# Attention loop of a fused perceiver layer: a value/output weight chunk in another PSUM bank, weight sums moved to later iterations, two engine orders changed

## The chip, the cores and the metric

One core of a Trainium2 chip runs the whole layer in one launch. The metric is device time in microseconds (us), the median of three runs. The engines are called as in the profile: PE (TensorE, matmuls), PEld (its weight loads), DVE (VectorE), ACT (ScalarE), POOL (GpSimd) and SP (SyncE, which only issues DMAs here).

## The reference, cut to what matters

Tokens `x` are 16 batches of 64, so 1024 rows of 512, handled as 8 tiles (`NT`) of 128 rows; one tile is a pair of batches. Each batch has a context of 512 rows of 512.

```
h  = layernorm(x)
q, k, v = h Wq', ctx Wk', ctx Wv'
s  = q k' / sqrt(512);  keep the 32 largest of each row;  p = softmax(s)
x1 = x + (p v) Wo' + bias
x2 = x1 + wave_attention(layernorm(x1))          # k, v, q, gate products, a long convolution, Wout
x3 = x2 + gelu(layernorm(x2) T(W1)' + b1) T(W2)' + b2
T(W) = round(W / mean|W|) clipped to -1..1       # needs the sum of |W| over all of W1 and of W2
```

## The kernel before

There is no tile framework: each engine has its program written out in order, and semaphores tie the engines together. An engine's instructions run in the order in which its program lists them, so an instruction that waits holds up all that are listed behind it.

Wq and Wk are folded into one matrix ahead of the loop (`m1`), and Wv and Wo into another (`wvo`, four chunks d = 0 to 3 by `wvo_step`, line 1379). Most products are split into a high and a low part (`three`, lines 1265 to 1267: three matmuls for one). A high part is copied out of PSUM by ACT, the low part is PSUM minus the high part, by DVE.

The attention loop has eight iterations i, one for each tile. PE in iteration i: `chunk(i, 0..2)` turns the context, `join(i-2)` turns the weighted context of an earlier tile (`amsb`), `chunk(i, 3)`, `ln2_turn(i-3)` turns the second layernorm of tile i-3, `score(i, 0)`, `score(i, 1)`, `project(i-2)` multiplies with `wvo`, `turn_prob(i-1)` turns the probabilities, `score(i, 2)`, `score(i, 3)`, `weigh(i-1)` multiplies probabilities with the context. All turns are line 1272 except the context's (line 1441).

DVE in iteration i: `block_part(i, 0)` (32x32 block turns of part of the context), the four rounds of `top8(i-1, ..)` that find the 32 largest scores, with `amt_lo_part(i-2)` after the third, `kept_part(i-1)`, `rinv_part`, `block_part(i, 1)`, `xt_lo_part` (the low part of the turned layernorm of tile i-3), `add_att(i-2)` (adds the projected attention to the residual), and `ln2_stats(i-2)` (its mean and variance). POOL makes a reciprocal root and a shift of these statistics (`rstd`). ACT in iteration i: `am_part(i-2)` copies the weighted context out of PSUM, `mt_part` copies the turned context, `amt_hi_part`, `xt_part`, `at_part(i-1)` copies the turned probabilities, `ln2_apply(i-2)` waits for POOL and normalizes, `scores_part(i)` copies the scores, `keep_exp(i)` takes the exponential.

The sums of |W1| and |W2| come from eight passes over 1 MB each (`wabs`, counted by `abs_ok`). Five are made early. The last three (k = 5, 6, 7) go through one buffer, `wab_late`: `late_load(k)` issues its DMA from ACT's queue, `late_abs(k)` sums it on ACT. `totals` (PE, line 1362) and `scales` (DVE, lines 1020 to 1023) turn the sums into two scale factors.

PSUM has eight banks. Bank 4 holds `wvo` chunks 0 and 3, then the turned probabilities and most turned layernorms, so `turn_prob` waits for what was there before. Bank 6 holds `project` and `totals`, bank 7 `join`.

Behind the loop comes a drain that ends tiles 6 and 7, mixed with the first products of the next stage (`k_product`, `v_product`, eight tiles each), whose results DVE takes out of PSUM (`k_raw`, `v_raw`).

Of the kernel before, what the change touches and what calls it, by code (L numbers as in the profile page):

```python
# [23 lines left out]
NT = B * T // P  # L24
DC = D // P
# [15 lines left out]
def perceiver_kernel(nc, x, ctx, wq, wk, wv, woT, bo, wgT, bg, freq, damp, phase, coup, woutT, bout, w1T, w2T, b2,  # L41
                     small, out):
    st = ExitStack()
    with st:
# [250 lines left out]

        def wvo_bank(d):

            return bank[(4, 5, 6, 4)[d]]

        def ctx_bank(j):  # L300

# [220 lines left out]
        def _(act):  # L522
# [75 lines left out]
            def split_hi(n, hi, a, b):  # L598

                act.wait_ge(wg_in[n], 16)  # L600
                act.activation(hi[:, a:b, :], wg_tile(n)[:, a:b, :], ACT.Copy).then_inc(wg_hi_ok[n], b - a)
# [27 lines left out]
            def at_part(p):  # L629

                act.wait_ge(prob_turned, p + 1)
                if p:
                    act.wait_ge(am_ps, p)
                act.activation(at[:, :, :, :], bank[4][:, :].rearrange("p (c b n) -> p b c n", c=SC, b=2),
                               ACT.Copy).then_inc(at_ok, 1)
# [23 lines left out]
            def late_load(k):  # L659

                if k == 5:
                    act.wait_ge(xbias_ok, 1)
                    act.wait_ge(qbias_ok, 1)
                else:
                    act.wait_ge(abs_ok, k)
                act.dma_start(w_place(k, wab_late[:, :]), w_chunk(k)).then_inc(late_in, 16)

            def late_abs(k):

                act.wait_ge(late_in, 16 * (k - 4))  # L670
                act.activation(wab_late[:, :], wab_late[:, :], ACT.Abs, accum_out=wabs[:, k:k + 1]).then_inc(abs_ok, 1)

            late_load(5)
            for i in range(NT):
                if i == 1:
                    wvo_hi_part(2)
                if i >= 2:
                    am_part(i - 2)
                mt_part(i, 0)
                mt_part(i, 1)  # L680
                if i >= 2:
                    amt_hi_part(i - 2)
                if i >= 3:
                    xt_part(NT + i - 3, i - 3, ln2_bank(i - 3))
                mt_part(i, 2)
                mt_part(i, 3)
                if i == 0:
                    abs_part(3)
                    abs_part(4)
                    act.wait_ge(abs_ok, 5)  # L690
                    wvo_hi_part(0)
                if i == 1:
                    wvo_hi_part(3)
                if i == NT - 1:
                    split_hi(0, wk_hi, 0, DC)
                if i >= 1:
                    at_part(i - 1)
                if i >= 2:
                    ln2_apply(i - 2)
                scores_part(i)  # L700
                keep_exp(i)
                if i == 0:
                    wvo_hi_part(1)
                if i < 3:
                    late_abs(5 + i)
                if i < 2:
                    late_load(6 + i)

            am_part(6)
            xt_part(NT + 5, 5, ln2_bank(5))  # L710
# [112 lines left out]
        def _(dve):  # L823
# [23 lines left out]
            def xt_lo_part(n, t, src):  # L847

                dve.wait_ge(xt_hi_ok, n + 1)
                dve.tensor_tensor(xt_lo[:, :, token(t)], src[:, :].rearrange("p (c n) -> p c n", c=DC),  # L850
                                  f(xt_hi[:, :, token(t)]), ALU.subtract).then_inc(xt_lo_ok, 1)
# [245 lines left out]
            for i in range(NT):  # L1097
                block_part(i, 0)
                if i == 0:
                    block_part(0, 1)  # L1100
                    wvo_lo_part(0)
                    continue
                top8(i - 1, 0)
                top8(i - 1, 1)
                if i == 1:
                    wvo_lo_part(1)
                    wvo_lo_part(2)
                if i == 3:
                    scales()
                top8(i - 1, 2)  # L1110
                if i >= 2:
                    amt_lo_part(i - 2)
                top8(i - 1, 3)
                kept_part(i - 1)
                rinv_part(i - 1)
                block_part(i, 1)
                if i >= 3:
                    xt_lo_part(NT + i - 3, i - 3, ln2_bank(i - 3))
                if i == 1:
                    wvo_lo_part(3)  # L1120
                    lag_parts()
                if i >= 2:
                    add_att(i - 2)
                    ln2_stats(i - 2)
                if i == NT - 1:
                    split_lo(0, wk_lo, wk_hi)
# [9 lines left out]
            split_lo(1, wv_lo, wv_hi)  # L1136
            dve.wait_ge(am_ps, NT)
            split_lo(2, wgq_lo, wgq_hi)
            add_att(6)
            amt_lo_part(7)  # L1140
            ln2_stats(6)
            add_att(7)
            ln2_stats(7)
# [118 lines left out]
        def _(pe):  # L1262
# [95 lines left out]
            def totals():  # L1358

                pe.wait_ge(abs_ok, 2 * DC)  # L1360
                pe.wait_ge(x1_ok, 1)
                pe.matmul(bank[6][:, 0:2 * DC], ones[:, :].to_broadcast([P, P]), wabs[:, :], start=True,
                          stop=True).then_inc(abssum_ps, 1)

            def wvo_step(d, vs):

                if vs[0] == 0:
                    if d == 0:
                        pe.wait_ge(wo_in, 16)
                        pe.wait_ge(wv_in, 16)  # L1370
                        pe.wait_ge(norm_ok, 1)
                    elif d == 1:
                        pe.wait_ge(mt_ok, DC)
                    elif d == 2:
                        pe.wait_ge(mix_ok, 1)
                    else:
                        pe.wait_ge(wvo_lo_ok, 1)
                for v in vs:
                    ins = pe.matmul(wvo_bank(d)[:, :], wvraw[:, v, token(d)], woraw[:, v, :], start=(v == 0),  # L1379
                                    stop=(v == DC - 1))  # L1380
                if vs[-1] == DC - 1:
                    ins.then_inc(wvo_ps, 1)
# [93 lines left out]
            def join(pair):  # L1476

                pe.wait_ge(am_ok, pair + 1)
                if pair:
                    pe.wait_ge(amt_lo_ok, pair)  # L1480
                else:
                    pe.wait_ge(xbias_ok, 1)
                turn(bank[7], amsb).then_inc(amt_ps, 1)

            def project(pair):

                pe.wait_ge(amt_lo_ok, pair + 1)
                if pair == 0:
                    pe.wait_ge(wvo_lo_ok, DC)
                else:  # L1490
                    pe.wait_ge(x1_ok, pair)
                if pair == 1:
                    pe.wait_ge(scale_ok, 1)
                for d in range(DC):
                    ins = three(bank[6][:, :], amt_hi[:, token(d)], amt_lo[:, token(d)], wvo_hi[:, d, :],
                                wvo_lo[:, d, :], d == 0, d == DC - 1)
                ins.then_inc(att_ps, 1)

            def turn_prob(pair):

                pe.wait_ge(kept_ok, pair + 1)
                if pair:
                    pe.wait_ge(at_ok, pair)
                else:
                    pe.wait_ge(wvo_lo_ok, DC)
                if pair >= 2:
                    pe.wait_ge(xt_lo_ok, NT + min(pair - 1, 5))
                turn(bank[4], prob).then_inc(prob_turned, 1)
# [15 lines left out]
            for i in range(NT):  # L1524
                chunk(i, 0)
                chunk(i, 1)
                chunk(i, 2)
                if i >= 2:
                    join(i - 2)
                chunk(i, 3)  # L1530
                if i >= 3:
                    ln2_turn(i - 3)
                if i == 3:
                    totals()
                score(i, 0)
                score(i, 1)
                if i >= 2:
                    project(i - 2)
                if i == 0:
                    wvo_step(0, whole)  # L1540
                if i == 1:
                    wvo_step(3, whole)
                    lag_turn()
                if i >= 1:
                    turn_prob(i - 1)
                score(i, 2)
                score(i, 3)
                if i >= 1:
                    weigh(i - 1)
                if i == 0:  # L1550
                    wvo_step(1, whole)
                    wvo_step(2, whole)
# [10 lines left out]
            join(7)  # L1563
            v_product(0, (2, 3))
            project(7)
            v_product(1, whole)
            ln2_turn(6)
            ln2_turn(7)
            for t in range(2, NT):
                k_product(t, whole)  # L1570
                v_product(t, whole)

# [164 lines left out]
```

## Time and profile before

| | |
|---|---|
| median of 3 runs | 434.29 us (434.23 to 435.08) |
| the profiled execution: device time | 435.38 us |
| the profiled execution: span from first to last instruction | 433.6 us |
| busy in the span: PE, PEld, DVE, ACT, POOL | 416.1, 298.6, 273.6, 194.2, 111.5 us |
| granted TensorE clock | 1.000 of full speed, which is 2.4 GHz |

Device time is 1.8 us more than the span. The busy time of PE includes modelled ends of pipelined matmuls, so two neighbours can overlap in the records. In a timeline, a line gives the start, the length, the engine, the source line and the operation; where the engine was idle before it for long enough, brackets give how long, and whose instruction ended the idle time. Iterations of the attention loop lie between about 50 and 165 us, the drain between 165 and 196 us.

### The profile page before, as it was taken

The page shows a single profiled execution, that of the slowest core. Times are in us where ns is not written, and L with a number is a line of the kernel's source. Part 1 is how long each engine was busy: PE and PEld are TensorE (multiplying, and loading weights), DVE is VectorE, ACT ScalarE, POOL GpSimd, SP SyncE. Part 2 cuts the span into 40 slices and gives each one's busy share as a digit, 9 for nine tenths or more (in the row PEclk, how much of TensorE's full clock was granted, in tenths as well). Part 3 has the DMA queues.
Part 4 walks back from the last instruction along what each step waited for, and adds up shares of the span by engine and source line. Part 5 has one row for each costly group of instructions (what it writes and reads, how often), then busy time and mean ns, then how long its engine had stood idle before and what let it go on. Part 6 is the DMA issues. An engine that isn't in the chain of part 4 may idle for free.

```text
span 433.6 us, 5447 instructions
## 1 busy us (share of the span) xinstructions
PE 416.1 (96%) x1917; PEld 298.6 (69%) x1917; DVE 273.6 (63%) x548; ACT 194.2 (45%) x285; POOL 111.5 (26%) x163
## 2 busy tenths in 40 slices
PE   6999998997999999989999999999999999999996
PEld 2587634354554555568888888887888888888884
DVE  3988666677888898669998445558743333533334
ACT  2695383644553465438885455426431111111110
POOL 3500350000000002010009503252256633333330
PEclk9999999999999999999999999999999999999999
DMA  7998999796877855225647000000000000200002
GB/s 210 425 379 254 311 268 336 208 258 211 240 184 238 288 202 168 97 98 193 221 168 192 3 25 2 0 0 2 0 0 2 0 0 2 97 2 1 2 0 97
DMA packets 60122, 58.34 MB, mean 135 GB/s; under 512 B 39488, under 2 KB 39488, under 8 KB 59072
## 3 DMA queue, kind: packets, MB, share of 16 engines
q1 hardware_dynamic: 58512, 54.86, 39.6%
q10 hardware_dynamic: 1584, 3.15, 2.0%
q8 instruction: 15, 0.25, 0.2%
q14 instruction: 11, 0.09, 0.1%
HBM read 55.88 MB, written 2.11 MB: 134 GB/s over the span
## 4 chain that ended last, share of the span: by engine, by line
PE 87%; DVE 6%; issue 3%; ACT 2%; DMA 1%; POOL 0%; DVEq 0%; ACTq 0%; SPq 0%
PE bank L1265 12%; PE bank L1266 11%; PE bank L1267 11%; PE bank L1682 7%; PE bank L1680 7%; PE bank L1666 6%; PE bank L1667 6%; PE bank L1458 6%; PE bank L1472 5%; PE bank L1272 4%; PE bank L1280 4%; PE bank L1379 3%; PE bank L1441 3%; DVE mt L1094 1%; PE bank L1636 1%
## 5 line engine op out<-in xcount | busy, mean ns | idle before, releaser
L816 ACT ACTIVATE g<-bank,b1c 128x512 f32<-128x512 f32 x32 | 22.0, 689 | 89.8 <-PE bank L1682 89.8
L1245 DVE CAST g_hi<-g 128x512 fp32r<-128x512 f32 x32 | 13.9, 434 | 72.6 <-ACT g L816 72.5
L459 POOL TENSOR_TENSOR ln_rs<-ln_ve,neg_half 128x1 f32<-128x1 f32 x24 | 14.8, 619 | 141.6 <-DVE ln_ve L845 141.2
L1666 PE MATMUL bank<-w2s,g_lo 128*128 128x512 f32 x128 | 50.0, 391 | 0.2 <-DVE g_lo L1247 0.2
L1680 PE MATMUL bank<-xt_lo,w1s 128*128 128x512 f32 x128 | 50.0, 391 | 0.0
L1682 PE MATMUL bank<-xt_hi,w1s 128*128 128x512 f32 x128 | 49.8, 389 | 0.0
L1667 PE MATMUL bank<-w2s,g_hi 128*128 128x512 f32 x128 | 49.8, 389 | 0.0
L506 POOL TENSOR_SCALAR w2s<-w2t 128x512 fp32r<-128x512 int8 x32 | 19.8, 620 | 63.8 <-PE bank L1667 63.8
L526 ACT ACTIVATE xn<-resid,ln_nb,ln_rs 128x512 f32<-128x512 f32 x24 | 19.3, 813 | 27.2 <-POOL ln_nb L461 27.2
L1458 PE MATMUL bank<-mt,qT 128*64 128x512 f32 x128 | 31.0, 605 | 0.0
L1666 PEld LDWEIGHTS bank<-w2s,g_lo 128*128 128x128 f32 x128 | 24.0, 188 | 5.6 <-issue 0.6
L1682 PEld LDWEIGHTS bank<-xt_hi,w1s 128*128 128x128 f32 x128 | 24.0, 188 | 4.9
L1667 PEld LDWEIGHTS bank<-w2s,g_hi 128*128 128x128 f32 x128 | 24.0, 188 | 4.9
L1680 PEld LDWEIGHTS bank<-xt_lo,w1s 128*128 128x128 f32 x128 | 24.0, 188 | 4.9
L1094 DVE STREAM_TRANSPOSE mt<-ctxr 128x512 f32<-128x512 f32 x32 | 20.8, 687 | 8.7 <-PE bank L1458 8.4
L1247 DVE TENSOR_TENSOR g_lo<-g,g_hi 128x512 fp32r<-128x512 f32 x32 | 22.2, 693 | 1.1
L1280 PE MATMUL bank<-wkraw,wqraw 128*128 128x512 f32 x32 | 17.1, 695 | 4.2 <-DMA wkraw<-wk 4.2
L502 POOL TENSOR_SCALAR w1s<-w1t 128x512 fp32r<-128x512 int8 x32 | 20.2, 632 | 0.0
L609 ACT ACTIVATE mt<-bank 128x512 f32<-128x512 f32 x32 | 17.4, 595 | 5.8 <-PE bank L1458 5.8
L495 POOL TENSOR_TENSOR qfT<-qfT,gate 128x512 f32<-128x512 f32 x8 | 10.4, 1296 | 34.7 <-ACT gate L782 34.7
L1472 PE MATMUL bank<-ctx,at 128*64 128x512 f32 x80 | 18.0, 592 | 0.0
L841 DVE BATCH_NORM_STATS2 ln_s<-resid 128x6 f32<-128x512 f32 x24 | 16.6, 692 | 1.8 <-DMA resid<-x 1.3
(238 smaller groups left out, 982.5 us busy)
## 6 DMA issues: line engine op xcount, KB each, us to landing
ctx<-ctx SPq DMA_DIRECT2D x10, 1024.0 KB, 8.3
ctxr<-ctx SPq DMA_DIRECT2D x32, 256.0 KB, 4.6
ctxr<-ctx SPq DMA_DIRECT2D x6, 1024.0 KB, 8.1
wab<-w1T SPq DMA_DIRECT2D x4, 1024.0 KB, 10.6
wgraw<-wgT SPq DMA_DIRECT2D x4, 1024.0 KB, 5.3
wst<-w1T SPq DMA_DIRECT2D x4, 1024.0 KB, 4.8
wst<-w2T SPq DMA_DIRECT2D x4, 1024.0 KB, 5.3
wab_late<-w2T ACTq DMA_DIRECT2D x3, 1024.0 KB, 12.2
```

Of the source, the lines that this page charges most:

```text
L1094: dve.transpose(out=mt[:, 2 + par, :].rearrange("p (m i) -> p m i", i=BLK), in_=raw_pair(i)[:, 16 * par:16 * par + 16, BLK * q:BLK * q + B ...
L1247: dve.tensor_tensor(g_lo[:, n % 2, :], g32[:, n % 2, :], f(g_hi[:, n % 2, :]), ALU.subtract).then_inc(g_lo_ok, 1)
L1265: pe.matmul(to, w_hi, x_lo, start=first, stop=False)
L1266: pe.matmul(to, w_lo, x_hi, start=False, stop=False)
L1267: return pe.matmul(to, w_hi, x_hi, start=False, stop=last)
L1280: ins = pe.matmul(bank[e][:, :], wqraw[:, o, token(e)], wkraw[:, o, :], start=(o == 0), stop=(o == DC - 1))
L1458: ins = pe.matmul(bank[2][par * T:par * T + T, :], qT[:, d, b * T:b * T + T], mt[:, 2 * (s % 2) + par, :], start=(s == 0), stop=(s == DC - 1))
L1472: ins = pe.matmul(bank[5][par * T:par * T + T, :], at[:, par, c, :], ctx_tile(2 * pair + par)[:, c, :], start=(c == 0), stop=(c == SC - 1))
L1666: pe.matmul(to, g_lo[:, n % 2, token(k)], w2s[:, n % 2, :], start=(c == 0), stop=False)
L1667: ins = pe.matmul(to, g_hi[:, n % 2, token(k)], w2s[:, n % 2, :], start=False, stop=(c == FC - 1))
L1680: pe.matmul(bank[n % 2][:, :], w1s[:, n % 2, d, :], xt_lo[:, d, half(n // FC)], start=(d == 0), stop=False)
L1682: ins = pe.matmul(bank[n % 2][:, :], w1s[:, n % 2, d, :], xt_hi[:, d, half(n // FC)], start=False, stop=(d == DC - 1))
```

## The change

1. `wvo` chunk 3 is computed in bank 7 in place of bank 4. The waits follow: `wvo_step(3)` waits for `xbias_ok` (the earlier user of bank 7), `join(0)` waits for all of `wvo_lo`, and `turn_prob(0)` waits only for `wvo_lo` chunk 0.
2. `late_abs(5..7)` go from the ends of ACT's iterations 0 to 2 to iterations 4 to 6, ahead of `at_part`; `late_load(5..7)` go from ahead of the loop and iterations 0 and 1 to iterations 3 to 5, behind `at_part`. `totals` and `scales` go from iteration 3 to iteration 7, `scales` behind the third round of `top8` in place of ahead of it, and `project(5)`, no longer `project(1)`, waits for them.
3. DVE's `xt_lo_part` goes ahead of `block_part(i, 1)`.
4. In the drain, DVE does `amt_lo_part(7)` ahead of `add_att(6)`, and PE spreads `ln2_turn(6)` and `ln2_turn(7)` over `v_product(1)` and `k_product(2)`.

```
-            return bank[(4, 5, 6, 4)[d]]
+            return bank[(4, 5, 6, 7)[d]]
...
-            late_load(5)
             for i in range(NT):
...
+                if 4 <= i <= 6:
+                    late_abs(1 + i)
                 if i >= 1:
                     at_part(i - 1)
+                if 3 <= i <= 5:
+                    late_load(2 + i)
                 if i >= 2:
                     ln2_apply(i - 2)
                 scores_part(i)
                 keep_exp(i)
                 if i == 0:
                     wvo_hi_part(1)
-                if i < 3:
-                    late_abs(5 + i)
-                if i < 2:
-                    late_load(6 + i)
...
-                if i == 3:
+                top8(i - 1, 2)
+                if i == NT - 1:
                     scales()
-                top8(i - 1, 2)
                 if i >= 2:
                     amt_lo_part(i - 2)
                 top8(i - 1, 3)
                 kept_part(i - 1)
                 rinv_part(i - 1)
-                block_part(i, 1)
                 if i >= 3:
                     xt_lo_part(NT + i - 3, i - 3, ln2_bank(i - 3))
+                block_part(i, 1)
...
             split_lo(2, wgq_lo, wgq_hi)
+            amt_lo_part(7)
             add_att(6)
-            amt_lo_part(7)
             ln2_stats(6)
...
             def totals():
...
-                pe.wait_ge(x1_ok, 1)
+                pe.wait_ge(x1_ok, NT - 3)
...
             def wvo_step(d, vs):
...
                     else:
-                        pe.wait_ge(wvo_lo_ok, 1)
+                        pe.wait_ge(xbias_ok, 1)
...
             def join(pair):
...
-                    pe.wait_ge(xbias_ok, 1)
+                    pe.wait_ge(wvo_lo_ok, DC)
...
             def project(pair):
...
-                if pair == 1:
+                if pair == NT - 3:
                     pe.wait_ge(scale_ok, 1)
...
             def turn_prob(pair):
...
-                    pe.wait_ge(wvo_lo_ok, DC)
+                    pe.wait_ge(wvo_lo_ok, 1)
...
-                if i == 3:
+                if i == NT - 1:
                     totals()
...
             project(7)
-            v_product(1, whole)
+            v_product(1, (0, 1))
             ln2_turn(6)
+            v_product(1, (2, 3))
+            k_product(2, whole)
             ln2_turn(7)
-            for t in range(2, NT):
+            v_product(2, whole)
+            for t in range(3, NT):
                 k_product(t, whole)
                 v_product(t, whole)
```

## Rows read from the trace of the kernel before

**Rows 1.** Busy time by stage: bounds, length, each engine, clock, DMA share, GB/s.

```profile
50.00:196.00 146.00, 137.12 (x670) 75.29 (x669) 110.29 (x237) 75.58 (x111) 17.84 (x24) 1.00 0.69 216
```

**Rows 2.** Timeline of PE, 73 to 194 us: start, length, operation, idle before it.

```profile
75.22 0.63 PE L1272 MATMUL bank<-ident,prob 128*128 128x128 f32 x4 [1.35 <-DVE wvo_lo L1006]
...
83.66 0.66 PE L1272 MATMUL bank<-ident,amsb 128*128 128x128 f32 x4 [1.06 <-ACT amsb L642]
...
98.44 0.66 PE L1272 MATMUL bank<-ident,amsb 128*128 128x128 f32 x4 [1.68 <-ACT amsb L642]
...
102.74 0.50 PE L1265 MATMUL bank<-wvo_lo,amt_hi 128*128 128x512 f32 x1 [0.77 <-DVE amt_lo L1083]
...
107.00 0.63 PE L1272 MATMUL bank<-ident,prob 128*128 128x128 f32 x4 [1.25 <-DVE xt_lo L850]
...
120.65 0.63 PE L1272 MATMUL bank<-ident,prob 128*128 128x128 f32 x4
...
122.97 3.60 PE L1472 MATMUL bank<-ctx,at 128*64 128x512 f32 x16
...
134.50 0.63 PE L1272 MATMUL bank<-ident,prob 128*128 128x128 f32 x4 [0.34 <-DVE xt_lo L850]
...
185.68 0.50 PE L1265 MATMUL bank<-wvo_lo,amt_hi 128*128 128x512 f32 x1 [0.44 <-DVE amt_lo L1083]
...
193.24 0.66 PE L1272 MATMUL bank<-ident,xn 128*128 128x128 f32 x4 [1.39 <-ACT xn L526]
```

**Rows 3.** Timeline of DVE: first top8 round of tiles 2, 4, 5, 6, 7, and between.

```profile
94.37 0.69 DVE L1062 MAX8 mx<-s_t 128x8 f32<-128x512 f32 x1 [1.07 <-ACT s_t L619]
...
125.01 0.69 DVE L1062 MAX8 mx<-s_t 128x8 f32<-128x512 f32 x1 [0.44 <-ACT s_t L619]
...
133.70 0.65 DVE L850 TENSOR_TENSOR xt_lo<-bank,xt_hi 128x512 fp32r<-128x512 f32 x1
134.28 0.74 DVE L1044 SCALAR_TENSOR_TENSOR resid<-bank,rinv,resid 128x512 f32<-128x512 f32 x1
...
138.66 0.69 DVE L1062 MAX8 mx<-s_t 128x8 f32<-128x512 f32 x1 [0.24 <-ACT s_t L619]
...
152.53 0.69 DVE L1062 MAX8 mx<-s_t 128x8 f32<-128x512 f32 x1
...
167.65 0.69 DVE L1062 MAX8 mx<-s_t 128x8 f32<-128x512 f32 x1 [1.56 <-ACT s_t L619]
```

**Rows 4.** Timeline of ACT: a weight sum, what follows it, two copies of the loop.

```profile
95.92 1.89 ACT L671 ACTIVATE wab_late<-wab_late 128x2048 f32<-128x2048 f32 x1
97.81 0.58 ACT L642 ACTIVATE amsb<-bank 128x512 f32<-128x512 f32 x1
...
121.31 0.60 ACT L634 ACTIVATE at<-bank 128x512 f32<-128x512 f32 x1 [3.41 <-PE bank L1272]
...
137.24 0.82 ACT L526 ACTIVATE xn<-resid,ln_nb,ln_rs 128x512 f32<-128x512 f32 x1 [1.48 <-POOL ln_nb L461]
```

**Rows 5.** Timeline of DVE: the scale factors in iteration 3, and the round behind them.

```profile
100.14 0.17 DVE L1020 TENSOR_REDUCE winv<-bank 128x2 f32<-128x8 f32 x1 [2.70 <-PE bank L1362]
...
100.62 0.67 DVE L1062 MAX8 mx<-work 128x8 f32<-128x512 f32 x1
```

**Rows 6.** Timeline of ACT in the drain.

```profile
183.88 0.60 ACT L649 ACTIVATE amt_hi<-bank 128x512 fp32r<-128x512 f32 x1 [1.42 <-PE bank L1272]
```

**Rows 7.** Timeline of DVE in the drain.

```profile
184.28 0.74 DVE L1044 SCALAR_TENSOR_TENSOR resid<-bank,rinv,resid 128x512 f32<-128x512 f32 x1
...
195.53 0.68 DVE L1165 TENSOR_TENSOR v_raw<-bank,bvb 128x512 f32<-128x512 f32 x1
```

**Rows 8.** The tile wab_late: its DMA issues (ns, min/median/max) and landing.

```profile
L666 ACTq DMA_DIRECT2D wab_late<-w2T x3: 374/383/425, 50.3 to 82.6; - x3
...
DMA to landing us min/median/max: 11.2/12.2/12.9
```

**Rows 9.** DMA issues: KB each, median us from issue to landing.

```profile
ctx<-ctx SPq DMA_DIRECT2D x10, 1024.0 KB, 8.3
```

More of the change, by code:

```diff
@@ L296, in wvo_bank @@
         def wvo_bank(d):
-            return bank[(4, 5, 6, 4)[d]]
+            return bank[(4, 5, 6, 7)[d]]
         def ctx_bank(j):
@@ L671, in late_abs @@
                 act.activation(wab_late[:, :], wab_late[:, :], ACT.Abs, accum_out=wabs[:, k:k + 1]).then_inc(abs_ok, 1)
-            late_load(5)
             for i in range(NT):
@@ L695, in _ @@
                     split_hi(0, wk_hi, 0, DC)
+                if 4 <= i <= 6:
+                    late_abs(1 + i)
                 if i >= 1:
                     at_part(i - 1)
+                if 3 <= i <= 5:
+                    late_load(2 + i)
                 if i >= 2:
@@ L703, in _ @@
                     wvo_hi_part(1)
[L704 to L707, printed above, removed]
             am_part(6)
@@ L1107, in _ @@
                     wvo_lo_part(2)
-                if i == 3:
+                top8(i - 1, 2)
+                if i == NT - 1:
                     scales()
-                top8(i - 1, 2)
                 if i >= 2:
@@ L1115, in _ @@
                 rinv_part(i - 1)
-                block_part(i, 1)
                 if i >= 3:
                     xt_lo_part(NT + i - 3, i - 3, ln2_bank(i - 3))
+                block_part(i, 1)
                 if i == 1:
@@ L1138, in _ @@
             split_lo(2, wgq_lo, wgq_hi)
+            amt_lo_part(7)
             add_att(6)
-            amt_lo_part(7)
             ln2_stats(6)
@@ L1360, in totals @@
                 pe.wait_ge(abs_ok, 2 * DC)
-                pe.wait_ge(x1_ok, 1)
+                pe.wait_ge(x1_ok, NT - 3)
                 pe.matmul(bank[6][:, 0:2 * DC], ones[:, :].to_broadcast([P, P]), wabs[:, :], start=True,
@@ L1376, in wvo_step @@
                     else:
-                        pe.wait_ge(wvo_lo_ok, 1)
+                        pe.wait_ge(xbias_ok, 1)
                 for v in vs:
@@ L1481, in join @@
                 else:
-                    pe.wait_ge(xbias_ok, 1)
+                    pe.wait_ge(wvo_lo_ok, DC)
                 turn(bank[7], amsb).then_inc(amt_ps, 1)
@@ L1491, in project @@
                     pe.wait_ge(x1_ok, pair)
-                if pair == 1:
+                if pair == NT - 3:
                     pe.wait_ge(scale_ok, 1)
@@ L1504, in turn_prob @@
                 else:
-                    pe.wait_ge(wvo_lo_ok, DC)
+                    pe.wait_ge(wvo_lo_ok, 1)
                 if pair >= 2:
@@ L1532, in _ @@
                     ln2_turn(i - 3)
-                if i == 3:
+                if i == NT - 1:
                     totals()
@@ L1565, in _ @@
             project(7)
-            v_product(1, whole)
+            v_product(1, (0, 1))
             ln2_turn(6)
+            v_product(1, (2, 3))
+            k_product(2, whole)
             ln2_turn(7)
-            for t in range(2, NT):
+            v_product(2, whole)
+            for t in range(3, NT):
                 k_product(t, whole)
```

## The prediction

> **What bounds the kernel now.** I read the busy time by stage first. PE is busy for 137.12 of the 146 us from 50 to 196 us [rows 1], so the stage that the change touches holds 8.88 us in which PE stands still. Elsewhere this change moves no work. Next I read PE's timeline for who ended each stop. In order [rows 2]: 1.35 us at turn_prob(0), which waits for the low part of wvo chunk 3; 1.06 and 1.68 us at join(0) and join(1), which wait for ACT's amsb; 0.77 us at project(1), for amt_lo; 1.25 us at turn_prob(2), for xt_lo; then 0.34 us and less in the later iterations; in the drain 0.44 us at project(7) and 1.39 us at ln2_turn(7). The reader is to see that the large stops lie in iterations 1 to 3 and in the drain, and that iterations 4 to 7 are nearly full.
>
> They are nearly full by accident, and this decides my number. The timeline of DVE shows a second loop as long as PE's. The first top8 round of tile 4 starts at 125.01, that of tile 5 at 138.66 [rows 3]: 13.65 us. That round waits for ACT's scores copy; this copy stands on ACT behind ln2_apply, which waited 1.48 us for POOL [rows 4]; POOL waits for DVE's ln2_stats; and these stand in DVE's order behind all of top8, xt_lo and add_att. So the four engines form a ring: top8, kept, xt_lo and block turns, add_att, statistics, POOL, ln2_apply, scores copy, top8. In that lap add_att followed xt_lo at once (134.28 behind 133.70, [rows 3]), so nothing in it waited for PE. 13.65 us is what a lap costs whatever PE does. PE's own iteration over nearly the same stretch, from turn_prob(3) to turn_prob(4), is 13.85 us less the 0.34 that it waited, 13.51 us [rows 2]. The ring is the longer one. Taking PE's small stops of iterations 4 to 7 away gains nothing by itself.
>
> **The change part by part.** Terms are in the profiled execution (435.38 us), which is 1.09 above the median of 434.29; I subtract the sum from the median.
>
> Bank 7 for chunk 3: turn_prob(0) no longer needs the last wvo_lo. Its other wait, for the probabilities, is on DVE ahead of that operation and over. Gain 1.35 us [rows 2]. Chunk 3 itself now waits for xbias_ok and join(0) for wvo_lo; both are met long before. If wvo_lo were late at join(0), seven matmul groups after it was used, it would cost no more than the 1.35 gained.
>
> Weight sums leave iterations 0 to 2: one costs ACT 1.89 us (95.92 to 97.81, where amsb follows at once, [rows 4]). join(0) and join(1) then wait only for the exponential and amsb, and PE's turns of the context cover these. Gain 1.06 at join(0). That is 2.41 us by iteration 2, where the chain from PE's turns to project(0) and add_att(0) paces DVE, so top8 of tile 2 moves from 94.37 [rows 3] to 91.96. A bound from the other side: this hand-over from PE to DVE could keep 0.4 us of the gain, by the size of the small stops (0.34).
>
> From here the ring rules. Four laps from tile 2 to tile 6 cost 4 x 13.65 = 54.60, so top8 of tile 6 starts at 146.56 in place of 152.53 [rows 3]: 5.97 us earlier. Of these, 2.41 came in with tile 2, and 3.56 are gained within the four laps. That is about what the three stops of iteration 3 come to (1.68 + 0.77 + 1.25 = 3.70, [rows 2]); the small stops behind them bring nothing more.
>
> totals and scales in iteration 7: scales costs DVE 0.48 us (100.14 to 100.62, [rows 5]) without its wait, since totals now stands on PE ahead of the scores of iteration 7 while DVE is still in top8; its one product costs PE the same in either iteration. It comes off iteration 3, whose saving is counted, and lengthens the lap of iteration 7 by 0.48. That lap was 167.65 - 152.53 = 15.12 us [rows 3] and becomes 15.60. The drain starts 5.97 - 0.48 = 5.49 us earlier.
>
> Weight sums in iterations 4 to 6: 1.89 us each on ACT ahead of at_part. ACT stood idle there for 3.41 us [rows 4], so 1.52 us are left and the cost is nothing, if the data is there. Behind the sum ACT has at_part, ln2_apply and the scores copy; weigh waits for the first, the ring for the others. Issuing the DMA costs 0.38 us of ACT's queue [rows 8] ahead of ln2_apply, inside the 1.48 us for which ACT waited for POOL [rows 4]. Is the data there? The load is issued behind at_part; ACT is free for the sum one lap less the idle time later, 13.65 - 3.41 = 10.24, less 0.60 of at_part [rows 4] and 0.38 of the issue: 9.3 us. Then come the 1.52 to spare, and 1.06 us from the end of at_part (121.31 + 0.60, [rows 4]) to weigh at 122.97 [rows 2], under PE's score groups. So a landing up to about 11.8 us costs nothing. The old landings took 11.2 to 12.9 us [rows 8], but in the crowded start; the DMA engines are busy for only 0.69 of this stage [rows 1], and a 1 MB context tile lands in 8.3 us [rows 9]. I take a landing near that row, below 11.8: cost zero. With 12.9 each time it is three times 1.1, so 3.3 us. The context loads get 1 MB more beside them in iterations 3 to 5; they are issued over one iteration ahead, and no stop of PE in [rows 2] is for a context tile.
>
> Here a page speaks to the same question. The Trainium skill, "DMA: Bandwidth & Descriptors", section "Queues, rings and completion order", says that each DMA engine takes the queue rows that have work in turn, packet by packet. By that a load from ACT's queue is not put behind SP's backlog but shares with it, which makes the short landing the likely one; the sum by the rule is the one with cost zero, by the row of the old place alone it is 3.3 us smaller.
>
> xt_lo ahead of the block turns: DVE does the same work, the ring is as long. xt_lo comes earlier for turn_prob by the two block turns, so PE's stop of 1.25 in iteration 3 and the 0.34s go there; but PE meets the ring at the next join instead, where ACT's amsb stands behind the exponential. Gain inside the laps counted above. The block turns come 0.58 us later (133.70 to 134.28, [rows 3]); score(i, 3) waits for them behind turn_prob and score(i, 2), and SP's load for the iteration after next starts that much later, with more than an iteration to land. Without that cover it would be 0.58 in each of the five iterations 3 to 7, 2.9 us.
>
> amt_lo(7) ahead of add_att(6): project(7) needs both, so the order cannot help it. And ACT's amt_hi ends at 183.88 + 0.60 = 184.48 [rows 6], while DVE was free for add_att at 184.28 [rows 7]. DVE now waits some 0.26 us with its sync. Loss 0.26.
>
> The drain's turns: ln2_turn(7) stands behind k_product(2), so its 1.39 us [rows 2] is covered. What is late next is v_raw(0) on DVE, which v_product(2) needs: DVE does it at 195.53 [rows 7] behind wgg's low parts, and its chain moves up only by about 1.0 relative to PE, since it hangs on ln2_turn(6). I book 1.39 less a new stop of 0.25 at v_product(2): gain 1.14. Bounds: 0 (DVE's chain not earlier) and 1.39.
>
> Sum: 5.49 - 0.26 + 1.14 = 6.37 us. 434.29 - 6.37 = 427.9 us (429.0 against the profiled 435.38).
>
> **The rivals.**
>
> (a) All stops go and nothing comes back. For it: each stop has its edit. Against: the lap of 13.65. It would give 434.29 - 8.88 = 425.4 us. Chance 0.12.
>
> (b) The ring as above, but the drain pays nothing: 434.29 - 5.49 + 0.26 = 429.1 us. For it: v_raw(0) is the last of a long DVE queue. Chance 0.08.
>
> (c) The late sums land late, at the old 12.9: 427.9 + 3.3 = 431.2 us. For it: the same queue, the same size, SP's loads in the same window. Against: the share 0.69. Chance 0.12, with milder landings between.
>
> (d) Slower than before: the same place, with ACT's late_abs held so long that at_part, ln2_apply and the scores copy queue up behind it in three laps. The price is three times the landing less 11.8; it eats the 6.37 at a landing of 13.9 us, and at 15 gives 434.29 - 6.37 + 9.6 = 437.5 us. Nothing in the trace lands that late for this tile (12.9 at most), and each wait also moves the next load's issue. Chance 0.03.
>
> (e) The change moves the bound and not the time: the ring already sets every iteration, also 1 to 3. Against: the stops there are ended by chunk 3 and by the sums, which are outside the ring. It would be 434.3. Chance 0.02.
>
> **How the numbers follow.** My forecast, the ring with a covered drain, has 0.63; its own range is 426.9 to 428.9, from the hand-over bound (0.4) and the drain's bounds. The range for 8 in 10 reaches to (a) on one side and part of the way to (c) on the other: 425.6 to 430.0. 0.2% of this kernel, 0.87 us, is about what a measurement can tell from no change. Cases (a), (b), (c) and the forecast are faster: 0.95. (e) is the same: 0.02. (d) is slower: 0.03.
>
> **What would show it.** In the changed kernel's trace: turn_prob(0) right behind the lag turn; no 1 us stop at join(0), join(1), project(1); top8 starts of tiles 3 to 6 spaced 13.6 to 13.7 us, tile 6 about 6 us earlier; small stops of PE now at join, ended by ACT's amsb, in place of turn_prob ended by xt_lo; ACT idle ahead of at_part shorter by about 1.9 in iterations 4 to 6 and ended by PE, not by a DMA; the gap of the last two top8 starts near 15.6; amt_lo(7) waiting for amt_hi; no stop at ln2_turn(7), at most a small one at v_product(2). I am wrong if top8 spacing falls below 13.5 (the ring was not a ring) or if ACT's late_abs is ended by its DMA and PE stops at weigh.

## The result and the profile after

The changed kernel takes 427.59 us (427.52 to 427.8 in four runs), the kernel before 434.27 beside it (434.23 to 435.08). The ratio is 0.9837, with a 95% interval of 0.9826 to 0.9849: 6.7 us faster. 427.9 was predicted, in a range of 425.6 to 430.0.

First a correction to be made in every comparison of the two traces. The profiled execution of before took 435.38 us, 1.1 above its median, that of after 427.57. These rows of PE's timeline show where most of it lies, before first:

```profile
4.22 13.48 PE L1280 MATMUL bank<-wkraw,wqraw 128*128 128x512 f32 x24 [4.22 <-DMA wkraw<-wk]
17.54 1.91 PE L1272 MATMUL bank<-ident,xn 128*128 128x128 f32 x16
```

```profile
4.01 12.75 PE L1279 MATMUL bank<-wkraw,wqraw 128*128 128x512 f32 x24 [4.01 <-DMA wkraw<-wk]
16.59 1.91 PE L1271 MATMUL bank<-ident,xn 128*128 128x128 f32 x16
```

The stage ahead of the loop, which the change does not touch, ended 0.95 us later in the one execution of before. At PE's first turn of the loop, ahead of any edit, it is 0.89 us (50.00 against 49.11), and so it still is at the low part of `wvo` chunk 3 on DVE (74.38 against 73.49). I take 0.89 off the times of before wherever I subtract. Line numbers of the helpers are one lower in after.

The stage by stage view of the changed kernel (bounds, length, then busy time of PE, PEld, DVE, ACT, POOL, granted clock, DMA share, GB/s):

```profile
50.00:196.00 146.00, 143.72 (x697) 80.94 (x696) 116.44 (x245) 79.55 (x117) 17.48 (x24) 1.00 0.76 231
```

PE stood still for 8.88 us of this stretch [rows 1]; now it is 2.28. What PE waited for, over the whole span (total us, times, longest):

```profile
PE bank L1279 <- DMA wkraw<-wk: 4.0, 1, 4.0
PE bank L1264 <- DVE resid L1043: 0.8, 1, 0.8
PE bank L1271 <- ACT amsb L642: 0.7, 1, 0.7
PE bank L1271 <- ACT xn L526: 0.3, 1, 0.3
```

One more, of 0.2 us, lies far behind the drain and was there before. And PE's timeline at the places of [rows 2]: `turn_prob(0)` behind the lag turn, one chunk and join of iteration 4, and the three stops that are left in the loop's end and the drain.

```profile
72.75 0.22 PE L1355 MATMUL bank<-ident,klag 64*16 64x64 f32 x1
72.90 0.66 PE L1271 MATMUL bank<-ident,prob 128*128 128x128 f32 x4
...
105.00 1.53 PE L1440 MATMUL bank<-ident,ctxr 128*128 128x128 f32 x12
106.63 0.66 PE L1271 MATMUL bank<-ident,amsb 128*128 128x128 f32 x4
...
160.42 0.66 PE L1271 MATMUL bank<-ident,xn 128*128 128x128 f32 x4 [0.32 <-ACT xn L526]
163.15 0.66 PE L1271 MATMUL bank<-ident,amsb 128*128 128x128 f32 x4 [0.70 <-ACT amsb L642]
179.32 0.47 PE L1264 MATMUL bank<-wvo_lo,amt_hi 128*128 128x512 f32 x1 [0.77 <-DVE resid L1043]
```

The five stops of iterations 1 to 3 are gone, and so is the one of 1.39 us at `ln2_turn(7)`. From this view alone one would say that PE is full and sets the pace. DVE's timeline says otherwise; these are the first rounds of `top8` of tiles 1 to 7, to be set beside [rows 3]:

```profile
76.77 0.65 DVE L1061 MAX8 mx<-s_t 128x8 f32<-128x512 f32 x1
90.80 0.69 DVE L1061 MAX8 mx<-s_t 128x8 f32<-128x512 f32 x1 [1.07 <-ACT s_t L619]
104.45 0.69 DVE L1061 MAX8 mx<-s_t 128x8 f32<-128x512 f32 x1 [1.28 <-ACT s_t L619]
118.10 0.70 DVE L1061 MAX8 mx<-s_t 128x8 f32<-128x512 f32 x1 [1.28 <-ACT s_t L619]
131.75 0.70 DVE L1061 MAX8 mx<-s_t 128x8 f32<-128x512 f32 x1 [1.28 <-ACT s_t L619]
145.40 0.70 DVE L1061 MAX8 mx<-s_t 128x8 f32<-128x512 f32 x1 [1.28 <-ACT s_t L619]
160.97 0.69 DVE L1061 MAX8 mx<-s_t 128x8 f32<-128x512 f32 x1 [1.57 <-ACT s_t L619]
```

Four laps of 13.65 us to the hundredth, then one of 15.57. The chain that ended last runs round the ring too (start, length, what):

```profile
100.17 0.64 DVE resid L1043
100.84 0.70 DVE ln_s L840
...
103.75 0.68 ACT s_t L619
104.45 0.70 DVE mx L1061
106.00 0.58 ACT amsb L642
106.63 0.66 PE bank L1271 x4
```

The reader is to see that PE's join hangs on DVE's `top8` by way of ACT, though PE's row at 106.63 lists no idle time. The listing hides it: from the start of the chunk to the join it is 1.63 us here, and 1.37 at `join(1)` (91.67 to 93.04), where nothing was late. So 0.26 us per lap is a stop that the timeline doesn't name. Ends of matmuls in the records are modelled, as the Trainium skill, "Perfetto Trace Analysis", section "Per-instruction lifecycle: what the profiler-reported window actually captures", also says: the end is estimated from the size of the instruction. The starts are to be compared, as here.

ACT from the load's issue in iteration 3 (the `ACTq` row) on, then in iteration 4 the late sum, `at_part` and `ln2_apply`, and the last line of the view of the tile `wab_late`:

```profile
99.87 0.42 ACTq L666 DMA_DIRECT2D wab_late<-w2T  x1
...
110.25 1.92 ACT L671 ACTIVATE wab_late<-wab_late 128x2048 f32<-128x2048 f32 x1
...
113.45 0.60 ACT L634 ACTIVATE at<-bank 128x512 f32<-128x512 f32 x1 [1.20 <-PE bank L1271]
...
116.68 0.81 ACT L526 ACTIVATE xn<-resid,ln_nb,ln_rs 128x512 f32<-128x512 f32 x1 [2.63 <-POOL ln_nb L461]
```

```profile
DMA to landing us min/median/max: 5.6/5.6/5.7
```

The load lands in 5.6 us, the sum comes 10.4 us behind the issue, and ACT still stands idle for 1.20 us behind it. `ln2_apply` waits for POOL for longer than in [rows 4]: 2.63 us.

The drain (answers to [rows 6] and [rows 7]):

```profile
177.19 0.60 ACT L649 ACTIVATE amt_hi<-bank 128x512 fp32r<-128x512 f32 x1 [1.41 <-PE bank L1271]
177.82 0.69 DVE L1082 TENSOR_TENSOR amt_lo<-bank,amt_hi 128x512 fp32r<-128x512 f32 x1
178.43 0.74 DVE L1043 SCALAR_TENSOR_TENSOR resid<-bank,rinv,resid 128x512 f32<-128x512 f32 x1
...
188.12 0.60 PE L1271 MATMUL bank<-ident,xn 128*128 128x128 f32 x4
188.62 0.50 PE L1264 MATMUL bank<-wv_lo,xt_hi 128*128 128x512 f32 x1
```

DVE's `amt_lo` now waits for ACT's `amt_hi`, and `add_att` behind it ends what `project(7)` waits for; the turn of tile 7 has no idle time. Up to the first matmul of `v_product(2)` the traces differ by 196.50 - 0.89 - 188.62 = 6.99 us. The medians differ by 6.68.

### The profile page after: what moved, and what is told of

The parts are those of the page before. It is cut to its first block, busy times and chain, and to the rows that moved or that the text cites. A ratio compares the mean times of both kernels' runs of the same rounds, so it can differ in the third digit from the quotient of the medians.

```text
span 425.8 us, 5447 instructions
## 1 busy us (share of the span) xinstructions
PE 415.1 (98%) x1917; PEld 298.4 (70%) x1917; DVE 272.4 (64%) x548; ACT 193.2 (45%) x285; POOL 111.8 (26%) x163
## 4 chain that ended last, share of the span: by engine, by line
PE 85%; DVE 7%; issue 3%; ACT 3%; POOL 1%; DMA 1%; DVEq 0%; SPq 0%; ACTq 0%
PE bank L1264 13%; PE bank L1265 12%; PE bank L1266 12%; PE bank L1684 7%; PE bank L1682 7%; PE bank L1668 7%; PE bank L1669 6%; PE bank L1457 5%; PE bank L1271 4%; PE bank L1279 4%; PE bank L1378 3%; PE bank L1471 2%; PE bank L1440 2%; DVE mt L1093 1%; DVE ln_s L840 1%
## 5 line engine op out<-in xcount | busy, mean ns | idle before, releaser
L459 POOL TENSOR_TENSOR ln_rs<-ln_ve,neg_half 128x1 f32<-128x1 f32 x24 | 14.9, 621 | 136.3 <-DVE ln_ve L844 135.9
L506 POOL TENSOR_SCALAR w2s<-w2t 128x512 fp32r<-128x512 int8 x32 | 19.9, 622 | 63.6 <-PE bank L1669 63.6
L495 POOL TENSOR_TENSOR qfT<-qfT,gate 128x512 f32<-128x512 f32 x8 | 10.4, 1299 | 34.5 <-ACT gate L781 34.5
```

## The experiments

Eleven kernels ran. The kernel before took 434.70 to 434.80 us beside them, a little more than above, so gains are compared by ratios; 0.001 is 0.43 us.

**e1: the block turns back ahead of `xt_lo`.** In the changed kernel:

```
+                block_part(i, 1)
                 if i >= 3:
                     xt_lo_part(NT + i - 3, i - 3, ln2_bank(i - 3))
-                block_part(i, 1)
```

> The changed kernel with DVE's order put back: block_part(i, 1) ahead of xt_lo_part. Ring theory (a lap top8, xt_lo, add_att, statistics, POOL, ln2_apply, scores copy costs 13.65 us and sets iterations 3 to 6): DVE does the same work, so top8 starts stay 13.65 to 13.85 apart, PE stops a little at turn_prob again, and the time is 0.1 to 0.6 us more than the changed kernel's 427.59, so 427.7 to 428.2. Rival (what PE stood still is what is gained): the 1.25 us of iteration 3 and the three or four stops of about 0.3 come back, 429.5 to 429.9.

428.07 us, ratio 0.9848 (0.9835 to 0.9862): 0.5 us slower than after. PE's waits of this kernel have the stops back:

```profile
PE bank L1271 <- DVE xt_lo L849: 2.1, 4, 1.0
```

2.1 us of listed PE stops cost some 0.5 us, since the laps stay at 13.64, 13.86, 13.66 and 13.83: from the first round of tile 1 to that of tile 7 it is 84.61 us, in after 84.20. In the time the 0.5 is not resolved, as the two intervals overlap. The order of these two is worth little by itself, as the ring says and a sum over PE's stops does not.

**e2: `add_att(6)` back ahead of `amt_lo(7)` in the drain.**

```
-            amt_lo_part(7)
             add_att(6)
+            amt_lo_part(7)
```

> The changed kernel with add_att(6) ahead of amt_lo(7) in the drain, as before. My step: DVE waited 0.26 us for amt_hi, so this is 0.2 to 0.3 us faster than 427.59, near 427.3. Rival (the new order is what pays in the drain): slower by 0.2 to 0.5, 427.8 to 428.1.

427.60 us, ratio 0.9838 (0.9824 to 0.9851). The time does not tell it from after. PE's timeline does, locally:

```profile
179.21 0.50 PE L1264 MATMUL bank<-wvo_lo,amt_hi 128*128 128x512 f32 x1 [0.44 <-DVE amt_lo L1082]
```

The stop is 0.44 us where after has 0.77, and from `top8(7)` to `project(7)` it is 18.05 us where after has 18.35. So the price of 0.3 is in the trace; in the time it stays unresolved. This trace has one stop more that after doesn't have: in iteration 7, at 147.52, PE waits 0.76 us for the DMA of a context tile. `join(6)` comes no later for it, 83.01 us behind `join(0)` where after has 82.99.

**e3: ACT copies the scores ahead of `ln2_apply`.** This takes the statistics, POOL and `ln2_apply` out of the ring and leaves all work in place.

```
+                scores_part(i)
                 if i >= 2:
                     ln2_apply(i - 2)
-                scores_part(i)
                 keep_exp(i)
```

> The changed kernel with ACT's scores_part(i) ahead of ln2_apply(i-2), so that top8 no longer hangs on the statistics and POOL. Ring theory: the ring is cut, top8 starts of tiles 2 to 6 come 13.3 to 13.5 us apart in place of 13.65, set by PE; 1.0 to 1.3 us over four laps, and some of the 1.57 us that DVE stands ahead of the last top8 (tile 7) goes too: 425.0 to 426.5. Rival (PE is already the bound of the loop, as no stop of PE is listed there): nothing to gain, 427.4 to 427.8.

424.94 us, ratio 0.9778 (0.9765 to 0.9791): 2.6 us faster than after. `top8` of tiles 3 and 4, and the stage of the laps:

```profile
102.98 0.65 DVE L1061 MAX8 mx<-s_t 128x8 f32<-128x512 f32 x1
...
116.34 0.65 DVE L1061 MAX8 mx<-s_t 128x8 f32<-128x512 f32 x1
```

```profile
102.98:143.03 40.05, 40.05 (x218) 22.16 (x216) 36.25 (x79) 25.96 (x40) 2.44 (x6) 1.00 1.00 302
```

Laps of 13.32 to 13.37, DVE no longer idle ahead of them, PE busy in all of the 40.05 us (in after 40.65 of 40.95 over the same laps). The four laps give 1.2 us, and the last, 14.45 us in place of 15.57, gives 1.1. Now PE does set the pace. The ring bound a kernel whose PE looked 99% busy.

**e4: the ring longer by one DVE operation.** In the changed kernel a spare `max` over the scores, whose result nobody reads, in iterations 3 to 6:

```
+        spare = sb("spare", [P, NT, 8])
...
                 rinv_part(i - 1)
+                if 3 <= i <= 6:
+                    dve.max(spare[:, i, :], work[:, :])
```

> The changed kernel with one more max over the 512 masked scores (into a spare tile, nobody waits for it) on DVE behind rinv_part in iterations 3 to 6. Alone it takes about 0.6 us. Ring theory: every one of the four laps grows by 0.6, top8 starts 14.25 apart, time 427.6 + 2.4 = 430.0. Rival (PE is the bound): DVE stands still 1.28 us ahead of each top8, so the 0.6 us are swallowed and the time stays at 427.5 to 427.9.

429.79 us, ratio 0.9891 (0.9877 to 0.9904): 2.3 us slower. DVE's timeline:

```profile
104.99 0.69 DVE L1062 MAX8 mx<-s_t 128x8 f32<-128x512 f32 x1 [1.27 <-ACT s_t L620]
...
112.48 0.68 DVE L1117 MAX8 spare<-work 128x8 f32<-128x512 f32 x1
...
119.22 0.69 DVE L1062 MAX8 mx<-s_t 128x8 f32<-128x512 f32 x1 [1.27 <-ACT s_t L620]
```

Laps of 14.23, longer by 0.58 each, and DVE is idle 1.27 us per lap as before. That idle time swallows nothing: it is the way over POOL and ACT, a part of the lap.

**e5: e3 and e4 together.**

> Both edits at once: ACT's scores_part ahead of ln2_apply (e3_scores_first) and the spare max of 0.6 us on DVE in iterations 3 to 6 (e4_longer_ring). Ring theory: with the ring cut, DVE has 0.7 us a lap to spare (0.29 and 0.43 us of idle time in the profile of e3), so the same 0.6 us that cost 2.2 us before are swallowed: within 0.4 us of e3's 424.94. Rival (DVE's sheer work is the bound, with or without the ring): 2.2 us more than e3, 427.1.

425.14 us, ratio 0.9786 (0.977 to 0.9802), within the interval of e3; laps 13.32 to 13.36. The same operation costs 2.3 us in the ring and nothing that can be measured once the ring is cut.

**e6: part 1 (bank 7 for chunk 3) alone, on the kernel before.**

```
-            return bank[(4, 5, 6, 4)[d]]
+            return bank[(4, 5, 6, 7)[d]]
...
-                        pe.wait_ge(wvo_lo_ok, 1)
+                        pe.wait_ge(xbias_ok, 1)
...
-                    pe.wait_ge(xbias_ok, 1)
+                    pe.wait_ge(wvo_lo_ok, DC)
...
-                    pe.wait_ge(wvo_lo_ok, DC)
+                    pe.wait_ge(wvo_lo_ok, 1)
```

> The kernel before with the first part alone (wvo chunk 3 in bank 7, the three waits that follow). My step: 1.35 us faster than before (1.2 to 1.5), ratio 0.9969. Rival (join(0), which waits for ACT behind the weight sum of iteration 1, swallows it): 0 to 0.4 us.

433.41 us, ratio 0.997 (0.9961 to 0.998): 1.3 us gained, for a stop of 1.35.

**e7: part 2 (sums, totals and scales moved) alone, on the kernel before.**

```
-            late_load(5)
...
+                if 4 <= i <= 6:
+                    late_abs(1 + i)
                 if i >= 1:
                     at_part(i - 1)
+                if 3 <= i <= 5:
+                    late_load(2 + i)
...
-                if i < 3:
-                    late_abs(5 + i)
-                if i < 2:
-                    late_load(6 + i)
...
-                if i == 3:
-                    scales()
                 top8(i - 1, 2)
+                if i == NT - 1:
+                    scales()
...
-                pe.wait_ge(x1_ok, 1)
+                pe.wait_ge(x1_ok, NT - 3)
...
-                if pair == 1:
+                if pair == NT - 3:
...
-                if i == 3:
+                if i == NT - 1:
                     totals()
```

> The kernel before with the second part alone (late loads and sums in iterations 3 to 6, totals and scales in iteration 7). Ring theory: 1.06 at join(0), four laps of 13.65 to 13.85 in place of 58.16 us together, so about 3.2, less 0.48 for scales in iteration 7: 3.8 us faster than before, ratio 0.9913. Rival (the PE stops of join(0), join(1), project(1), turn_prob(2) all go): 4.76 us, ratio 0.9890.

430.43 us, ratio 0.9903 (0.989 to 0.9915): 4.2 us gained, between 3.7 and 4.8. Up to `v_product(2)` the trace gives 3.9 (191.64 against 196.50, less 0.97 of an earlier start). Its laps are 13.65, 13.88, 13.66 and 13.87, then 15.57. The time lies between the two expectations and does not tell them apart; the laps do, and so does the stop at `turn_prob(2)`, which stays (0.97 us, by `xt_lo`) where the rival has it go. The third late load landed after 11.0 us, and its sum waited 0.75 us for it; no stop of PE followed at `weigh`. The sums are the largest part of the gain.

**e8: PE's drain order undone.** In the changed kernel:

```
-            v_product(1, (0, 1))
+            v_product(1, whole)
             ln2_turn(6)
-            v_product(1, (2, 3))
-            k_product(2, whole)
             ln2_turn(7)
-            v_product(2, whole)
-            for t in range(3, NT):
+            for t in range(2, NT):
```

> The changed kernel with PE's order in the drain put back (v_product(1) whole, ln2_turn(6), ln2_turn(7), k_product(2)). My step: 1.14 us slower than 427.59 (1.0 to 1.4), ratio to before 0.9863, and the stop of 1.4 us at ln2_turn(7) is back. Rival (v_raw(0) on DVE sets the end of the drain in either order): 0 to 0.3 us slower, ratio 0.9837 to 0.9844.

429.25 us, ratio 0.9873 (0.9859 to 0.9888): 1.56 us slower than after. The stop is back in PE's timeline:

```profile
187.09 0.66 PE L1271 MATMUL bank<-ident,xn 128*128 128x128 f32 x4 [1.39 <-ACT xn L526]
```

From `project(7)` to `v_product(2)` it is 10.79 us, in after 9.30. The difference of 1.49 is more than the listed 1.39.

**e9: the late loads issued late.** In the changed kernel each load is issued in the iteration of its sum, not one earlier:

```
-                if 3 <= i <= 5:
-                    late_load(2 + i)
...
+                if 4 <= i <= 6:
+                    late_load(1 + i)
                 mt_part(i, 2)
                 mt_part(i, 3)
```

> The changed kernel with each late_load issued half an iteration before its late_abs (behind xt_part in iterations 4 to 6) in place of behind at_part one iteration earlier. Landing took 5.6 us in the changed kernel, so ACT now stands in late_abs until the data is there, and at_part, and with it weigh on PE, wait behind it. My step (the sums are free only while the data is there ahead of at_part): from issue a lap of 5.6 landing, 2.0 sum, 0.6 at_part, 4.9 to the next join, 2.4 to the next issue, so some 15.4 us in place of 13.65 in three laps, 3.5 to 5.5 us slower than 427.59, ratio to before 0.992 to 0.997, late_abs ended by its DMA in the profile. Rival (ACT is off the path, the ring's copies come later anyway): 0 to 1 us slower, ratio below 0.986.

447.40 us, ratio 1.0291 (1.0269 to 1.0314): 19.8 us slower than after and slower than before. The sign is as expected, the size four to five times as large. The view of `wab_late`, and PE and ACT in the first of the three laps:

```profile
DMA to landing us min/median/max: 9.2/9.4/9.8
```

```profile
118.03 1.91 ACT L671 ACTIVATE wab_late<-wab_late 128x2048 f32<-128x2048 f32 x1 [7.73 <-DMA wab_late<-w2T]
```

```profile
120.57 5.53 PE L1471 MATMUL bank<-ctx,at 128*64 128x512 f32 x16 [5.35 <-ACT at L634]
```

```profile
126.15 0.60 ACT L642 ACTIVATE amsb<-bank 128x512 f32<-128x512 f32 x1 [2.68 <-PE bank L1471]
```

and the stage by stage view of 118 to 126 us:

```profile
118.00:122.00 4.00, 1.43 (x4) 0.53 (x6) 0.17 (x1) 3.77 (x5) 0.00 (x0) 0.50 0.59 135
122.00:126.00 4.00, 4.00 (x14) 0.99 (x10) 3.83 (x10) 0.72 (x1) 0.00 (x0) 0.70 0.00 0
```

Two things add up on PE. The sum waits for its DMA (7.73, 7.23 and 7.08 us in the three laps), and `at_part` and with it `weigh` stand behind it on ACT: PE stops for 5.35, 4.84 and 4.68 us, 14.9 in all. And PE comes back at half its clock: granted 0.50 in the first 4 us and 0.70 in the next, and `weigh` takes 5.53, 5.63 and 5.76 us in place of 3.60 in after, 6.1 more in all. The scores copy stands behind the sum too, and `top8` starts late (DVE idle 5.07 us ahead of 121.83), but that runs beside PE's stop and adds nothing: the next `amsb` waits for `weigh` on PE, not for `top8`. The three disturbed laps are 17.44, 20.27 and 20.22 us and the last one 18.52, together 19.9 us over after's, which is the whole loss. The two terms make 21.0; 0.8 of the difference is the unlisted 0.26 us per lap of after, which is gone here (1.36 us from the chunk at 126.03 to the join at 127.39).

The expected lap of 15.4 us, from issue to issue, was 20.71 (108.20 to 128.91). Of the difference, 4.2 us is the landing with its issue, taken as 5.6 from the one trace of after and 9.2 to 9.8 here; 1.9 is `weigh` at the lower clock, which was not booked; the way from the join to the next issue was booked 0.9 too long.

**e10: e3, and in the drain `add_att(6)` and `ln2_stats(6)` ahead of DVE's wait for the last weighted context (`am_ps`).**

```
             split_lo(1, wv_lo, wv_hi)
+            add_att(6)
+            ln2_stats(6)
             dve.wait_ge(am_ps, NT)
             split_lo(2, wgq_lo, wgq_hi)
             amt_lo_part(7)
-            add_att(6)
-            ln2_stats(6)
```

> e3_scores_first, and in the drain DVE does add_att(6) and ln2_stats(6) while it would stand still ahead of split_lo(2), so only amt_lo(7) is left between split_lo(2) and project(7). The one stop of PE left in the stage (0.77 us at project(7)) goes: 0.6 to 0.8 us faster than e3's 424.94, 424.2, ratio 0.9761. Rival (amt_hi(7) of ACT or the next wait takes its place): 0 to 0.3 us faster.

424.22 us (423.59 to 424.57), ratio 0.9759 (0.9745 to 0.9773): the fastest of all, 3.4 us ahead of after by the ratio. PE waits only at the start, and for 0.2 us far behind the drain:

```profile
PE bank L1279 <- DMA wkraw<-wk: 4.1, 1, 4.1
```

```profile
50.00:196.00 146.00, 145.98 (x716) 84.59 (x715) 120.95 (x250) 84.90 (x120) 17.89 (x24) 1.00 0.75 230
```

The 0.8 us at `project(7)` that e3 still had is gone. Against e3 it is 0.7 us, with overlapping intervals.

**e11: e3's edit alone, on the kernel before.**

> The kernel before with one edit that the change does not have: ACT's scores_part ahead of ln2_apply. Ring theory: the ring set iterations 4 to 7 of the kernel before too, hidden under its small stops, so three laps of 13.65 to 13.87 become about 13.45 and the last 15.1 about 14.1; some 2.0 us faster than before (1.3 to 2.6), ratio 0.994 to 0.997. Rival (only PE's listed stops can be gained, and those of iterations 4 to 7 are 0.34 and less): 0 to 0.5 us, ratio above 0.9985.

432.35 us, ratio 0.9941 (0.9928 to 0.9954): 2.5 us gained. Two of its `top8` starts:

```profile
109.31 0.65 DVE L1062 MAX8 mx<-s_t 128x8 f32<-128x512 f32 x1
122.81 0.65 DVE L1062 MAX8 mx<-s_t 128x8 f32<-128x512 f32 x1
```

From tile 3 on the laps of `top8` are 13.50, 13.49, 13.86 and 13.62; the last was 15.12 in [rows 3]. But these starts also move because the copy itself is now listed earlier, so what is gained is to be read from PE's joins, with 0.54 us of an earlier start taken off. 1.0 us is there at `join(1)` already, whose stop was 1.68 us in [rows 2]:

```profile
96.91 0.66 PE L1272 MATMUL bank<-ident,amsb 128*128 128x128 f32 x4 [0.68 <-ACT amsb L642]
```

In iteration 2 of before, ACT waits 2.31 us for POOL ahead of `ln2_apply`, and the scores copy, the exponential and the weight sum stand behind it; here the sum starts 1.0 us earlier. 0.9 us comes from `join(2)` to `join(6)`, where the laps are 13.50, 13.50, 13.50 and 14.16 in place of 13.65, 13.84, 13.66 and 14.45, and 0.5 behind that. So the way over POOL already had a hold on the kernel before, in its iterations 4 to 7 and, through the weight sum, in iteration 3.

## Why the prediction was right, and what was off

**Bank 7.** 1.35 predicted, 1.3 measured alone (e6). The waits that were moved cost nothing.

**Early iterations.** `top8` of tile 2 was to come 2.41 us earlier. With the start taken off it came 94.37 - 0.89 - 90.80 = 2.68 earlier. The hand-over from PE to DVE kept nothing; the listed stops were a little short of the real ones.

**The ring.** Four laps of 13.65 were predicted from one lap of the trace before, and four of 13.65 came, so 3.56 us were gained in them as forecast. e3, e4 and e5 show by three edits that it is a ring: cut, it lets the lap fall to 13.32 to 13.37; lengthened by 0.58, it makes each lap 0.58 longer; cut and lengthened, it leaves the lap of the cut ring. e11 shows the same hold on the kernel before. Rival (a), all stops gone at 425.4, failed on it; e3 and e10 get there and below by cutting it. One step beside it was off: I put PE's own iteration at 13.51 us, 13.85 less the listed 0.34. It is 13.32 to 13.37 (e3). The same matmuls took less, so the difference is idle time that the listing hides. The predicted small stops at join are there, 0.26 us each, but unlisted, except for 0.70 in the last lap.

**Scales in the last lap.** 15.60 predicted, 15.57 measured.

**The late sums.** Cost zero, as forecast: ACT had 1.20 us left of the 1.52 that were booked. That the load landed in 5.6 us, where I expected one near 8.3 and allowed 11.8, was luck: from the same place in ACT's program it took 5.4 to 11.0 us over the traces. The allowance bears that, as no stop of PE followed at 11.0 either (e7). The Trainium skill, "DMA: Bandwidth & Descriptors", section "Queues, rings and completion order", has the engines take turns between queue rows. No run here shows the turns by themselves; the landings went by which load was issued first (last section).

**Rival (d)'s price left out the clock.** I had it as three times the landing less 11.8, with nothing else. e9 makes its mechanism happen. ACT stood in the sums for 7.73, 7.23 and 7.08 us; less the 1.52 and 1.06 to spare that makes 14.3 us, and PE's new stops come to 14.9. So the wait was priced rightly. What was missing is PE's lower clock after each stop, 6.1 us in `weigh`; the loss of 19.8 us is 1.4 times the price. That it would be slower than before once the data is late enough is right.

**`xt_lo` ahead of the block turns.** The cover of the block turns held in after, where no stop of PE is for a score product or a context tile; e2, with the same order, has one of 0.76 us for a context tile, which cost nothing there. Whether the later block turns caused it was not tested. By itself the swap gives 0.5 us by the median and 0.4 by the trace (e1), not resolved in the time, where I booked nothing by itself.

**The drain.** `amt_lo(7)` first was to lose 0.26 us. From `top8(7)` to `project(7)` after takes 18.35 us, before 18.03: 0.32 lost; by e2 0.30 in the trace, though not resolved in the time. The turn of tile 7 is the mis-sized term: 1.14 booked, 1.5 measured (e8; from `project(7)` to `v_product(2)` 10.82 us before, 9.30 after). Of the new stop of 0.25 at `v_product(2)` only about 0.1 came: from the turn's start to the next product it is 0.50 us, against 0.41 in e8, where nothing is late. And the old stop was nearer 1.6 than the listed 1.39. Rival (b) failed on this.

**The sum.** By the trace: 2.68 + 3.56 - 0.45 (lap 7) - 0.32 + 1.52 = 6.99. By the experiments: 1.3 (e6) + 4.2 (e7) + 0.5 (e1) + 1.5 (e8) - 0.3 (e2) = 7.2. Measured: 6.7. I booked 6.37; the early iterations and the drain together gave 0.6 us more. The remaining 0.3 to 0.5 us between the parts and the whole were not pursued; the interval of each ratio alone is 0.4 us or more to either side.

## What to carry to other kernels

When PE looks full, look for a second loop of the same length over the other engines, and read its period from a lap in which nothing waited for PE: that period, not the sum of PE's stops, is the floor, and the same DVE operation costs all or nothing depending on whether it lies on it. Compare starts, not listed idle times, where ends are modelled. An instruction that only has to run sometime, such as ACT's normalization here, stands best behind the one for which the ring waits.

## What the runs showed of the hardware that was not expected

The same 1 MB load from ACT's queue landed in 11.2 to 12.9 us in the crowded start [rows 8] and in 5.4 to 11.0 us in the loop, and there the landing goes with the order of issue. In after the first load was issued 0.33 us ahead of SP's next four context loads (99.87 against 100.20) and landed in 5.7 us; in e3 0.64 us behind the first of them (99.86 against 99.22), and it took 9.7. Of the twelve loads issued 0.3 to 0.4 us ahead (after, e2, e4, e8), ten landed in 5.4 to 5.9 us and two in 8.5 and 9.1; the eighteen issued level with SP or behind it (e1, e3, e5, e7, e9, e10) took 7.2 to 11.0. No run changed this order alone, so the cause is not shown.

A stop of PE of about 5 us in the loop brings it back at a granted clock of 0.50, which is 1.2 GHz: in e9 from 118 to 122 us, where PE stood still up to 120.57, after 5.35 us without work. `weigh` behind it took 5.53 us in place of 3.60, so the stop's price rose by 1.9 us; behind the stops of 4.84 and 4.68 us it took 5.63 and 5.76. The 1 to 1.7 us stops of the kernel before had shown nothing of the kind; its granted clock is 1.000.
